# Layer 0's tables in tiles of their own, ten clears moved into the front's loop, and the destination logits' scan moved into layer 3's edge phase

## The chip, the cores and the metric

The kernel runs on one core of a Trainium2 chip. The metric is the device time of one execution in microseconds (us); the median of the runs is compared. Lower is better. The engines are called as the profile calls them: PE (TensorE), DVE (VectorE), ACT (ScalarE), POOL (GpSimd) and SP (SyncE). SP, ACT and POOL each issue DMA transfers on a queue of their own (q1, q10 and q0), and all three queues run on the same 16 DMA engines.

## What is computed

Four graph layers run over 12,500 nodes with 128 features and 200,000 edges that are sorted by destination. Each layer normalizes the nodes, applies a ReLU and adds the layer's result to `x`:

```
h = relu(layernorm(x)); x = x + L0(h)   # L0: e = leaky(src[s] + dst[d]); softmax over the edges of d, 4 heads, with self loops
h = relu(layernorm(x)); x = x + L1(h)   # L1: relu(sum over a source's edges of (lin(h)[d] + edge_attr_64 @ W + b))
h = relu(layernorm(x)); x = x + L2(h)   # L2: radial basis of the distance, an MLP gives a filter; sums by destination, MLP
h = relu(layernorm(x)); x = x + L3(h)   # L3: logit = leaky(al[s] + ar[d]) + edge_attr_16 @ W_e; softmax by destination
```

`al` and `ar` are four numbers a node, one for each head.

## The kernel before, in words

The edges are padded to 200,704 and lie as 128 partitions x `S` = 1568 slots, so that each partition holds a run of sorted edges. An edge phase works through them in 56 chunks of `JC` = 28 slots: 14 turns of 4 chunks with 4 row buffers `R`. In every chunk POOL gathers one row for each slot with 28 indirect DMAs of 128 rows (L1158), and DVE scales the rows and adds them up slot by slot (L1203). SP stores the running sums, loads the next source indices (`sidx`, L1070), and loads what else the chunk needs. The phases are separated by a barrier of all engines, and the queues of a phase are waited for before it ends.

Values that belong to a destination are spread over that destination's edges by a fill: a DRAM buffer with a row per edge is cleared, POOL scatters each node's row to the first of its edges, and DVE then copies it forward over the slots of the same destination (`keep` is 1 where a slot has the destination of the slot before it).

**Front phase.** It takes the nodes in `NG` = 14 groups of 7 x 128. In one turn DVE normalizes group `g` (`norm`), PE transposes and multiplies, ACT squares, takes the root and evicts, and DVE writes the two tables of layer 0 for the group before (`table`, L393 to L401): for each node 128 features and 4 scores, once as a source (`tab0s`) and once as a destination (`tab0d`). Both halves lie in one tile `tab[q]` of 264 floats a node, and SP stores each half by itself (L252, L253), 132 floats a node. There are three such tiles in turn. SP waits for all stores at the phase's end (L261). In the same turns ACT issues clears of `spread`, the buffer of 132 floats for every edge: there are 4 x 14 = 56 clears of 1848 KB, each from a tile of zeros (`clear`, L1885). ACT issues two in each turn, one at its start and one at its end.

**Layer 0's edge phase.** ACT issues the other 28 clears first. POOL gathers the rows of chunks 0 and 1 (56 indirect DMAs), waits until all 56 clears have landed (`k.cleared`), scatters the 98 columns of `tab0d` to `spread` (L1170), and goes on with the gathers of chunks 2 and 3. SP loads the first chunk of `spread` into `F` only after all scatters have landed (L1100, then L1076), and DVE's fill of it (L985) begins the work on chunk 0.

**Fill phase.** For layer 3 only the four `ar` of a destination are needed for each edge, and the node phase before has scattered them to `starts` (4 floats for every edge). A phase of its own turns them into `k.AR`: SP loads all of `starts` into `z` (L1817, 3136 KB), POOL then replaces each partition's first slot by the value of that partition's first destination (L1823), and DVE runs four scans over the 1568 slots, one for each head (L1829), which write `k.AR` as head by slot.

**Layer 3's edge phase.** SP issues four index loads, then the edge attributes `eft` of chunks 0 and 1 (L1078). POOL starts its gathers when the first indices are in. DVE waits for chunk 0's 28 gathers and for PE's scores, and adds `k.AR` in its first operation on the chunk (L1238).

## Time and profile before

| | |
|---|---|
| median of 3 runs | 10536.11 us (10534.25 to 10547.55) |
| profiled execution | 10540.08 us, span 10538.3 us |
| busy, share of the span | POOL 73%, DVE 55%, PE 52%, PE weight load 42%, ACT 21% |
| DMA | 1376.60 MB, 131 GB/s over the span; q0 24.7%, q1 21.6%, q10 2.5% of the 16 engines' time |
| ACT's clears | 56 of 1848 KB, 105.98 MB, all of q10 |

The shares are means over the whole program. The phases have different limits: the front lies in the first 278 us, layer 0's edge phase begins there, and layer 3's begins at 8357 us. Times in the rows count from the span's start. POOL's busy time is one indirect DMA after another, and between two of them the profile shows 0.3 us that it calls issue. The DMA share of a window is the time that packets took, divided by the time of 16 engines; where several queues are served at once it can pass 1.

### The profile page before, as it was taken

The page shows a single profiled execution, that of the slowest core. Times are in us where ns is not written, and L with a number is a line of the kernel's source. Part 1 is how long each engine was busy: PE and PEld are TensorE (multiplying, and loading weights), DVE is VectorE, ACT ScalarE, POOL GpSimd, SP SyncE. Part 2 cuts the span into 40 slices and gives each one's busy share as a digit, 9 for nine tenths or more (in the row PEclk, how much of TensorE's full clock was granted, in tenths as well). Part 3 has the DMA queues.
Part 4 walks back from the last instruction along what each step waited for, and adds up shares of the span by engine and source line. Part 5 has one row for each costly group of instructions (what it writes and reads, how often), then busy time and mean ns, then how long its engine had stood idle before and what let it go on. Part 6 is the DMA issues. An engine that isn't in the chain of part 4 may idle for free. (4 is left out here: it accounts for less than half of the span.)

```text
span 10538.3 us, 101524 instructions
## 1 busy us (share of the span) xinstructions
PE 5441.3 (52%) x26343; PEld 4445.3 (42%) x26343; DVE 5845.6 (55%) x14795; ACT 2255.3 (21%) x4309; POOL 7717.3 (73%) x6982
## 2 busy tenths in 40 slices
PE   6056656554475555555551276667676433333330
PEld 5056656553364444444441243434343333333330
DVE  8078777776564444444441745554554354545555
ACT  2011111112343333333331133333322200000003
POOL 3477777776688888888888077777777677777775
PEclk7577777776555555555555556665656655555555
DMA  9655555554465555555554533434343244444442
GB/s 320 273 191 199 192 191 192 191 175 128 106 110 88 89 89 89 89 88 88 88 88 36 197 119 123 129 121 131 121 129 92 66 113 120 113 120 113 120 113 85
DMA packets 600450, 1376.60 MB, mean 131 GB/s; under 512 B 172454, under 2 KB 429323, under 8 KB 548851
## 3 DMA queue, kind: packets, MB, share of 16 engines
q0 software_dynamic: 400176, 461.91, 24.7%
q1 hardware_dynamic: 191850, 805.43, 21.6%
q10 hardware_dynamic: 8064, 105.98, 2.5%
q14 instruction: 318, 2.60, 0.1%
q8 instruction: 42, 0.69, 0.0%
HBM read 737.57 MB, written 635.23 MB: 130 GB/s over the span
## 5 line engine op out<-in xcount | busy, mean ns | idle before, releaser
L1158 POOL DMA_INDIRECT e_row<-tab,e_sidx x3136 | 2987.9, 953 | 1226.6 <-issue 955.1
L1540 POOL DMA_INDIRECT by_src<-e_sums,e_to x1568 | 2488.2, 1587 | 522.8 <-issue 373.7
L1158 POOL DMA_INDIRECT e_row<-tab0s,e_sidx x1568 | 1507.6, 962 | 486.4 <-issue 477.6
L1203 DVE SCALAR_TENSOR_TENSOR e_row<-e_row,e_kb 128x132 f32<-128x132 f32 (+1 forms) x4536 | 1621.3, 357 | 162.5 <-DVE e_row L1203 0.2
L1409 PE MATMUL e_scp<-wet,e_eft 16*128 16x4 f32 x3136 | 677.5, 349 | 1289.2 <-DMA e_eft<-in_edge_attr_T 1289.2
L1700 PE MATMUL e_sps<-e_f,e_same 128*128 128x128 f32 x3136 | 769.4, 427 | 1110.4 <-issue 1067.9
L1379 PE MATMUL e_eT<-ident,e_row 128*128 128x128 f32 x3136 | 706.8, 311 | 1029.8 <-DMA e_row<-tab0s,e_sidx 619.1
L1409 PEld LDWEIGHTS e_scp<-wet,e_eft 16*128 16x128 f32 x3136 | 672.8, 327 | 1294.1 <-issue 671.2
L1700 PEld LDWEIGHTS e_sps<-e_f,e_same 128*128 128x128 f32 x3136 | 706.9, 330 | 1151.5 <-issue 1094.2
L985 DVE SCALAR_TENSOR_TENSOR e_f<-e_f,e_kb 128x132 f32<-128x132 f32 x3018 | 1077.9, 357 | 109.3
L1379 PEld LDWEIGHTS e_eT<-ident,e_row 128*128 128x128 f32 x3136 | 545.5, 218 | 1033.6 <-issue 934.7
L1612 DVE TENSOR_TENSOR e_dup<-e_same,before 128x512 f32<-128x512 f32 x385 | 264.6, 687 | 1163.7 <-ACT e_same L1652 1160.9
L1685 PE MATMUL e_vps<-we,e_attr 65*128 65x128 f32 x3136 | 804.3, 437 | 0.0
L1685 PEld LDWEIGHTS e_vps<-we,e_attr 65*128 65x128 f32 x3136 | 689.8, 324 | 169.5 <-issue 110.5
L1649 ACT ACTIVATE e_same<-e_bps,e_scol 128x128 f32<-128x128 f32 x1568 | 447.7, 369 | 1355.5 <-POOLq L1539 1110.8
L1436 PE MATMUL e_wps<-fw,e_u 128*128 128x128 f32 x3136 | 686.5, 387 | 0.0
L1380 PE MATMUL e_eT<-ident,e_f 128*128 128x128 f32 x3136 | 669.5, 299 | 0.0
L1436 PEld LDWEIGHTS e_wps<-fw,e_u 128*128 128x128 f32 x3136 | 587.2, 280 | 143.3 <-issue 143.3
L1419 PE MATMUL e_zps<-e_rbf,fw 51*128 51x512 f32 x784 | 573.3, 861 | 29.4 <-ACT e_rbf L1317 29.4
L1328 ACT ACTIVATE e_rT<-e_eT 128x512 f32<-128x512 f32 x392 | 234.1, 597 | 1459.9 <-PE e_eT L1380 1449.4
L1380 PEld LDWEIGHTS e_eT<-ident,e_f 128*128 128x128 f32 x3136 | 541.2, 216 | 0.0
L1331 ACT ACTIVATE e_wx<-e_df 128x112 f32<-128x112 f32 x112 | 30.0, 268 | 2276.9 <-DVE e_df L1258 2276.9
(309 smaller groups left out, 7709.7 us busy)
## 6 DMA issues: line engine op xcount, KB each, us to landing
rows<-e_row SPq DMA_DIRECT2D x110, 1904.0 KB
e_f<-spread SPq DMA_DIRECT2D x112, 1848.0 KB, 7.7
spread<-zero_rows ACTq DMA_DIRECT2D x56, 1848.0 KB
rows<-e_row SPq DMA_DIRECT2D x55, 1792.0 KB, 6.7
e_attr<-in_edge_attr_T SPq DMA_DIRECT2D x56, 896.0 KB, 11.3
e_row<-tab,e_sidx POOLq DMA_INDIRECT x3136, 2.5
by_src<-zero_rows SPq DMA_DIRECT2D x98, 480.0 KB
n_part<-by_src SPq DMA_DIRECT2D x98, 448.0 KB, 6.3
```

What stands on the lines that cost most here:

```text
L985: self.ch.link(self.v.scalar_tensor_tensor(out=self.F[:, j, :], in0=prev, scalar=self.kb[:, j:j + 1], in1=self.F[:, j, :], op0=ALU.mult, o ...
L1158: pool.indirect_dma_start(R[q][:, j, 0:GC], None, table, bass.IndirectOffsetOnAxis(ap=sidx[q][:, j:j + 1], axis=0)).then_inc(tail_in[j // ...
L1203: ch.link(v.scalar_tensor_tensor(out=rq[:, j, 0:SUM], in0=prev, scalar=kb[q][:, j:j + 1], in1=rq[:, j, 0:SUM], op0=ALU.mult, op1=ALU.add))
L1379: pe.matmul(o, R[q][:, 4 * b + j, 0:D], k.ident[:, :], start=True, stop=False)
L1380: mm = pe.matmul(o, F[z][:, 4 * b + j, 0:D], k.ident[:, :], start=False, stop=True)
L1409: mm = pe.matmul(scp[z][:, j * HEADS:(j + 1) * HEADS], eft[z][:, j * P:(j + 1) * P], k.wet[:, :], start=True, stop=True)
L1419: pe.matmul(ring(zps, q * NB + b), k.fw1[lo:lo + 51, :], rbf[q % 2][lo:lo + 51, at:at + 512], start=True, stop=True).then_inc(z_ready, 1)
L1436: mm = pe.matmul(ring(wps, q * NB + b, j), u[:, (4 * b + j) * P:(4 * b + j + 1) * P], k.fw2[:, :], start=False, stop=(j == 3))
L1540: pool.indirect_dma_start(k.by_src[j % SUMS], bass.IndirectOffsetOnAxis(ap=to[q][:, j:j + 1], axis=0), sums[q][:, j, :], None, compute_op= ...
L1649: a1 = act.activation(same[z][:, j, :], bps[z][:, j * P:(j + 1) * P], ACT.Square, bias=scol[:, 4 * b + j:4 * b + j + 1], scale=-1.0)
L1685: mm = pe.matmul(vps[z][:, j * P:(j + 1) * P], attr[w][0:65, (4 * b + j) * P:(4 * b + j + 1) * P], k.we[0:65, :], start=True, stop=True)
L1700: mm = pe.matmul(sps[z][:, j * D:(j + 1) * D], same[z][:, j, :], F[w][:, 4 * b + j, 0:D], start=True, stop=True)
```

## The change

Three edits:

- **Tables.** The tile `tab[q]` becomes two tiles `tabs[q]` and `tabd[q]` of 132 floats a node. DVE's operations stay the same in number and shape, and so do the two stores of a group; what a store reads is now one run of 7 x 132 floats in each partition instead of seven runs.
- **Clears.** From turn 3 to turn 12 of the front ACT issues three clears in a turn instead of two. So 38 of the 56 are issued in the front, and 18 at the start of layer 0's edge phase.
- **Logits.** The fill phase is gone. In layer 3's edge phase SP loads `starts` into `AR` right behind its four index loads and ahead of the edge attributes, POOL gathers the first destinations' values into a tile `first` ahead of its edge gathers, and DVE, once both are in, copies `first` over slot 0 and scans `AR` in place, head by head. `AR` now lies slot by head, so the scans write, and the chunk's first operation reads, every fourth float.

```diff
@@ front_phase, tiles
-    TW = 264
...
-        tab = [ph.sb(f"tab{q}", [P, GT, TW]) for q in range(3)]
+        tabs, tabd = ([ph.sb(f"{x}{q}", [P, GT, 132]) for q in range(3)] for x in ("tabs", "tabd"))
@@ front_phase, SyncE
-                sp.dma_start(k.tab0s.rearrange("(p t) c -> p t c", t=NT)[:, group(g), :], tab[q][:, :, 0:132]).then_inc(tab_out[q], 16)
-                sp.dma_start(k.tab0d.rearrange("(p t) c -> p t c", t=NT)[:, group(g), :], tab[q][:, :, 132:264]).then_inc(tab_out[q], 16)
+                sp.dma_start(k.tab0s.rearrange("(p t) c -> p t c", t=NT)[:, group(g), :], tabs[q][:, :, :]).then_inc(tab_out[q], 16)
+                sp.dma_start(k.tab0d.rearrange("(p t) c -> p t c", t=NT)[:, group(g), :], tabd[q][:, :, :]).then_inc(tab_out[q], 16)
@@ front_phase, VectorE, table(g)
-                ch.step(v.tensor_tensor(tb[:, :, 132:260], pc[:, :, D:2 * D], bc_mid(k.b0[:, D:2 * D], GT), ALU.add))
+                ch.step(v.tensor_tensor(td[:, :, 0:D], pc[:, :, D:2 * D], bc_mid(k.b0[:, D:2 * D], GT), ALU.add))
...
@@ front_phase, ScalarE
+            clears = [2 * g + max(0, min(g - 3, 10)) for g in range(NG + 1)]
             for g in range(NG):
-                k.clear(act, 2 * g)
+                k.clear(act, clears[g])
...
-                k.clear(act, 2 * g + 1)
+                for n in range(clears[g] + 1, clears[g + 1]):
+                    k.clear(act, n)
@@ edge_phase, tiles
         if layer == 3:
+            AR, first = ph.sb("AR", [P, S, HEADS]), ph.sb("first", [P, HEADS])
+            ar_in, first_in, ar_filled = ph.sem("ar_in"), ph.sem("first_in"), ph.sem("ar_filled")
@@ edge_phase, SyncE
             for q in range(BUFS):
                 load_idx(q, bass.ds(q * JC, JC))
+            if layer == 3:
+                sp.dma_start(AR[:, :, :], k.starts[0:k.EP, :].rearrange("(p s) c -> p s c", s=S)).then_inc(ar_in, 16)
@@ edge_phase, GpSimd
+            if layer == 3:
+                pool.indirect_dma_start(first[:, :], None, k.ar_tab, bass.IndirectOffsetOnAxis(ap=k.first_dst[:, 0:1], axis=0)).then_inc(first_in, 16)
@@ edge_phase, VectorE
+            if layer == 3:
+                v.wait_ge(ar_in, 16)
+                v.wait_ge(first_in, 16)
+                ch.link(v.tensor_copy(AR[:, 0, :], first[:, :]))
+                for h in range(HEADS):
+                    v.tensor_tensor_scan(out=AR[:, :, h], data0=k.keep[:, 0:S], data1=AR[:, :, h], initial=0.0,
+                                         op0=ALU.mult, op1=ALU.add).then_inc(ar_filled, 1)
+                v.wait_ge(ar_filled, HEADS)
...
-                    ch.link(v.tensor_tensor(sc[:, :, :], rq[:, :, 128:132].rearrange("p j h -> p h j"), k.AR[:, :, bass.ds(at, JC)], ALU.add))
+                    ch.link(v.tensor_tensor(sc[:, :, :], rq[:, :, 128:132].rearrange("p j h -> p h j"), AR[:, bass.ds(at, JC), :].rearrange("p j h -> p h j"), ALU.add))
@@ edge_phase, ScalarE
-                for n in range(2 * k.NG, 4 * k.NG):
+                for n in range(2 * k.NG + 10, 4 * k.NG):
                     k.clear(act, n)
@@ fill_phase, removed whole
-def fill_phase(nc, k):
-
-    S = k.S
-    with Phase(nc, "fill") as ph:
-        z = ph.sb("z", [P, S, HEADS])
...
-            sp.dma_start(z[:, :, :], k.starts[0:k.EP, :].rearrange("(p s) c -> p s c", s=S)).then_inc(z_in, 16)
...
-            pool.wait_ge(z_in, 16)
-            pool.indirect_dma_start(z[:, 0, :], None, k.ar_tab, bass.IndirectOffsetOnAxis(ap=k.first_dst[:, 0:1], axis=0)).then_inc(first_in, 16)
...
-            v.wait_ge(first_in, 16)
-            for h in range(HEADS):
-                v.tensor_tensor_scan(out=k.AR[:, h, :], data0=k.keep[:, 0:S], data1=z[:, :, h], initial=0.0,
-                                     op0=ALU.mult, op1=ALU.add).then_inc(filled, 1)
@@ gnn_program
-        k.AR = sb("AR", [P, HEADS, k.S])
-        fill_phase(nc, k)
         edge_phase(nc, k, a, 3)
```

The first place is ACT at the end of the front and the start of layer 0's edge phase; `spread<-zero_rows` is a clear. Before:

```order
L1885 DMA spread<-zero_rows 128x3696 x2
L504 ACTIVATE front_sq<-front_cen 128x896
L506 ACTIVATE front_v<-front_v 128x7
L508 ACTIVATE front_hT<-front_psA 128x896
L510 ACTIVATE front_rT<-front_psA,front_bsum 128x896
L517 ACTIVATE front_sign<-front_fine,front_half_up 128x196 x7
L1885 DMA spread<-zero_rows 128x3696
L521 ACT_TABLE_LOAD
L521 ACTIVATE front_misc<-front_misc 128x1568
L87 UNCONDITIONAL_BRANCH
L1305 UNCONDITIONAL_BRANCH
L1885 DMA spread<-zero_rows 128x3696 x28
```

Now:

```order
L1875 DMA spread<-zero_rows 128x3696 x3
L504 ACTIVATE front_sq<-front_cen 128x896
L506 ACTIVATE front_v<-front_v 128x7
L508 ACTIVATE front_hT<-front_psA 128x896
L510 ACTIVATE front_rT<-front_psA,front_bsum 128x896
L517 ACTIVATE front_sign<-front_fine,front_half_up 128x196 x7
L1875 DMA spread<-zero_rows 128x3696
L522 ACT_TABLE_LOAD
L522 ACTIVATE front_misc<-front_misc 128x1568
L87 UNCONDITIONAL_BRANCH
L1321 UNCONDITIONAL_BRANCH
L1875 DMA spread<-zero_rows 128x3696 x18
```

Ahead of the last turn stand three clears instead of two (so it is behind ten turns), and 18 instead of 28 stand ahead of the edge phase's loop.

The second place is POOL between the last scatters of the node phase and layer 3's gathers. Before:

```order
L702 DMA starts<-n_tab,start_row 213248x4 x28
L87 UNCONDITIONAL_BRANCH
L90 ISA
L1819 UNCONDITIONAL_BRANCH
L1823 DMA fill_z<-ar_tab,first_dst 128x4
L87 UNCONDITIONAL_BRANCH
L90 ISA
L1146 UNCONDITIONAL_BRANCH
L1158 DMA e_row<-tab,e_sidx 128x132 x112
```

Now:

```order
L703 DMA starts<-n_tab,start_row 213248x4 x28
L87 UNCONDITIONAL_BRANCH
L90 ISA
L1151 UNCONDITIONAL_BRANCH
L1154 DMA e_first<-ar_tab,first_dst 128x4
L1165 DMA e_row<-tab,e_sidx 128x132 x112
```

One end of a phase (L87, L90) is gone, and the small gather stands right ahead of the edge gathers.

The third place is DVE at the start of layer 3's edge phase. Before:

```order
L1829 SCALAR_TENSOR_TENSOR AR<-keep,fill_z 128x1568 x4
L87 UNCONDITIONAL_BRANCH
L1176 UNCONDITIONAL_BRANCH
L1179 MEMSET last 128x132
L1181 MEMSET last 128x4
L1297 UNCONDITIONAL_BRANCH
L1297 ISA
L1217 COPY e_kb<-keep 128x29
```

Now:

```order
L1186 MEMSET last 128x132
L1188 MEMSET last 128x4
L1209 COPY e_AR<-e_first 128x4
L1211 SCALAR_TENSOR_TENSOR e_AR<-keep,e_AR 128x1568 x4
L1313 UNCONDITIONAL_BRANCH
L1313 ISA
L1233 COPY e_kb<-keep 128x29
```

The four scans stand behind the phase's first operations and ahead of the loop over the chunks; a copy of 4 columns is new.

## Rows read from the trace of the kernel before

**Rows 1.** The page, costliest groups: the edge gathers of layer 0 on GpSimd; busy time, mean ns, idle before.

```profile
L1158 POOL DMA_INDIRECT e_row<-tab0s,e_sidx x1568 | 1507.6, 962 | 486.4 <-issue 477.6
```

**Rows 2.** Waits from 0 to 700 us: engine line waited for, us in total, times, longest.

```profile
DVE e_f L985 <- DMA e_f<-spread: 273.7, 1, 273.7
...
POOL spread L1170 <- DMA spread<-zero_rows: 69.8, 1, 69.8
...
DVE front_s L356 <- ACT front_sq L504: 15.3, 11, 4.4
```

**Rows 3.** Timeline around layer 0's start: start us, us, engine, line, operation, idle before.

```profile
277.83 32.91 ACTq L1885 DMA_DIRECT2D spread<-zero_rows  x14
...
357.00 0.94 POOL L1158 DMA_INDIRECT e_row<-tab0s,e_sidx  x1 [0.30 <-issue]
...
427.78 1.00 POOL L1170 DMA_INDIRECT spread<-e_f,start_row  x1 [69.83 <-DMA spread<-zero_rows]
```

**Rows 4.** Windows: engines' busy us and counts, PE's clock, DMA share, GB/s.

```profile
20.00:103.00 83.00, 61.61 (x567) 50.59 (x568) 67.52 (x123) 25.34 (x49) 37.88 (x40) 0.79 0.98 339
103.00:278.00 175.00, 122.70 (x915) 100.16 (x913) 144.49 (x252) 55.25 (x109) 55.66 (x56) 0.70 0.94 308
...
360.00:420.00 60.00, 0.00 (x0) 0.00 (x0) 0.00 (x0) 1.28 (x1) 0.00 (x0) 0.50 1.01 426
```

**Rows 5.** DMA queues from 278 to 428 us, ScalarE's: packets, MB, share of 16 engines.

```profile
q10 hardware_dynamic: 4032, 52.99, 84.4%
```

**Rows 6.** DMA queues, SyncE's: from 268 to 279 us, then from 206 to 222 us.

```profile
q1 hardware_dynamic: 1836, 0.95, 47.1%
...
q1 hardware_dynamic: 1874, 0.97, 28.6%
```

**Rows 7.** The same from 2780 to 2790 us: one store of layer 1's table, tab<-n_tab.

```profile
q1 hardware_dynamic: 144, 0.47, 11.8%
```

**Rows 8.** ScalarE's clear issued at 293.1 us, and the timeline from 300 to 400 us.

```profile
L1885 ACTq DMA_DIRECT2D spread<-zero_rows x1: 17672/17672/17672, 293.1 to 293.1; - x1
...
293.08 92.02 ACTq L1885 DMA_DIRECT2D spread<-zero_rows  x15
```

**Rows 9.** ScalarE's timeline in the front: the clears between two turns, twice.

```profile
213.40 0.85 ACTq L1885 DMA_DIRECT2D spread<-zero_rows  x2
...
229.26 0.82 ACTq L1885 DMA_DIRECT2D spread<-zero_rows  x2
```

**Rows 10.** The front's end, 255 to 300 us: SyncE's last wait, VectorE's last operation.

```profile
SPq L261 <- DMA tab0d<-front_tab: 6.6, 1, 6.6
...
273.26 1.79 DVE L495 SCALAR_TENSOR_TENSOR cut<-front_misc 128x1568 f32<-128x1568 f32 x1
```

**Rows 11.** Timeline of the fill phase and of layer 3's first chunk, 8300 to 8412 us.

```profile
8330.24 0.35 SPq L1817 DMA_DIRECT2D fill_z<-starts  x1
8340.56 0.98 POOL L1823 DMA_INDIRECT fill_z<-ar_tab,first_dst  x1 [18.27 <-DMA fill_z<-starts]
8342.85 13.37 DVE L1829 TENSOR_TENSOR_SCAN AR<-keep,fill_z 128x1568 f32<-128x1568 f32 x4 [36.73 <-DMA fill_z<-ar_tab,first_dst]
...
8357.27 1.77 SPq L1070 DMA_DIRECT2D e_sidx<-in_src  x4
...
8359.87 0.96 POOL L1158 DMA_INDIRECT e_row<-tab,e_sidx  x1 [18.32 <-DMA e_sidx<-in_src]
...
8363.72 24.05 PE L1409 MATMUL e_scp<-wet,e_eft 16*128 16x4 f32 x112 [51.25 <-DMA e_eft<-in_edge_attr_T]
...
8396.33 0.35 DVE L1238 TENSOR_TENSOR e_sc<-e_row,AR 128x112 f32<-128x112 f32 x1 [38.39 <-DMA e_row<-tab,e_sidx]
```

**Rows 12.** Waits of GpSimd, 540 to 2500 us; of GpSimd and VectorE, 8350 to 10400 us.

```profile
POOL e_row L1158 <- issue: 460.8, 1512, 0.3
...
POOL e_row L1158 <- issue: 477.5, 1567, 0.3
...
DVE e_sc L1238 <- DMA e_row<-tab,e_sidx: 829.9, 56, 38.4
```

More of the change, by code:

```diff
@@ L386, in table @@
                 q = g % 2
-                tb = tab[g % 3]
+                ts, td = tabs[g % 3], tabd[g % 3]
                 pc = psC[:, 0:GT * 256].rearrange("p (t c) -> p t c", c=256)
@@ L392, in table @@
                     v.wait_ge(tab_out[g % 3], g // 3 * 32)
-                ch.step(v.tensor_tensor(tb[:, :, 0:D], pc[:, :, 0:D], bc_mid(k.b0[:, 0:D], GT), ALU.add))
-                ch.step(v.tensor_tensor(tb[:, :, 132:260], pc[:, :, D:2 * D], bc_mid(k.b0[:, D:2 * D], GT), ALU.add))
+                ch.step(v.tensor_tensor(ts[:, :, 0:D], pc[:, :, 0:D], bc_mid(k.b0[:, 0:D], GT), ALU.add))
+                ch.step(v.tensor_tensor(td[:, :, 0:D], pc[:, :, D:2 * D], bc_mid(k.b0[:, D:2 * D], GT), ALU.add))
                 v.wait_ge(self_ps, g + 1)
-                ch.step(v.tensor_tensor(tb[:, :, 128:132], sc[:, :, 0:4], bc_mid(bsc[:, 0:4], GT), ALU.add))
+                ch.step(v.tensor_tensor(ts[:, :, 128:132], sc[:, :, 0:4], bc_mid(bsc[:, 0:4], GT), ALU.add))
                 if g == 10:
@@ L400, in table @@
                 ch.step(v.tensor_tensor(k.sself[:, group(g), :], sc[:, :, 8:12], bc_mid(bsc[:, 8:12], GT), ALU.add))
-                v.tensor_tensor(tb[:, :, 260:264], sc[:, :, 4:8], bc_mid(bsc[:, 4:8], GT), ALU.add).then_inc(tab_ready, 1)
+                v.tensor_tensor(td[:, :, 128:132], sc[:, :, 4:8], bc_mid(bsc[:, 4:8], GT), ALU.add).then_inc(tab_ready, 1)
             def edges():
@@ L1804, in _ @@
             v.tensor_tensor(row[:, D:132], row[:, D:132], dg[:, 1, 0:HEADS], ALU.add).then_inc(fixed, 1)
-def fill_phase(nc, k):
-    S = k.S
-    with Phase(nc, "fill") as ph:
-        z = ph.sb("z", [P, S, HEADS])
-        z_in, first_in, filled = ph.sem("z_in"), ph.sem("first_in"), ph.sem("filled")
-        block = ph.block()
-        @block.sync
-        def _(sp):
-            sp.dma_start(z[:, :, :], k.starts[0:k.EP, :].rearrange("(p s) c -> p s c", s=S)).then_inc(z_in, 16)
-        @block.gpsimd
-        def _(pool):
-            pool.wait_ge(z_in, 16)
-            pool.indirect_dma_start(z[:, 0, :], None, k.ar_tab, bass.IndirectOffsetOnAxis(ap=k.first_dst[:, 0:1], axis=0)).then_inc(first_in, 16)
-        @block.vector
-        def _(v):
-            v.wait_ge(first_in, 16)
-            for h in range(HEADS):
-                v.tensor_tensor_scan(out=k.AR[:, h, :], data0=k.keep[:, 0:S], data1=z[:, :, h], initial=0.0,
-                                     op0=ALU.mult, op1=ALU.add).then_inc(filled, 1)
 def gnn_program(nc, a):
```

## Prediction

> **What bounds the kernel now.** I first asked the page which engine sets the pace. In layer 0's edge phase POOL issues 1568 gathers of 962 ns, and nearly all of its idle time between them, 477.6 us, is "issue", 0.3 us at a time [rows 1]. The waits say the same of layer 0 from 540 us on (1512 waits, only issue) and of the whole of layer 3 (1567), where DVE waits 829.9 us in 56 chunks for gathered rows [rows 12]. So both edge phases run at POOL's pace, and whatever lets POOL start earlier moves the rest of the program by the same amount. That is the test for each edit: when does POOL start?
>
> At layer 0 it starts twice. The waits up to 700 us show that its first scatter waited 69.8 us for a clear, and that DVE began only when the scatters had been through, after 273.7 us [rows 2]. The timeline gives the times: POOL's 56th gather ends at 357.9, the scatters begin at 427.8 [rows 3]. What holds the clears back is the DMA engines: from 360 us on, with POOL idle too, they are busy with a share of 1.01 and move 426 GB/s [rows 4]. So the path runs through DMA time here, from about 20 us until the last clear lands.
>
> At layer 3 the timeline shows a serial chain before POOL's first edge gather: SP loads `starts`, POOL gathers, DVE scans, and only at 8357.27 are the indices asked for [rows 11].
>
> **The clears.** Ten of 28 leave the edge phase. The 28 took 84.4% of 150 us of DMA time [rows 5], or 4.5 us for one, so ten are worth 45 us, if the front's DMA engines have room for them. Room comes from two places.
>
> First, idle DMA. Against the 1.01 of full engines the front stood at 0.98 for 83 us and 0.94 for 175 us [rows 4]: 2.5 + 12.3 = 14.8 us.
>
> Second, the stores of the tables. The last pair, 0.95 MB in 1836 packets of mostly 528 bytes, used 47.1% of 11 us, which is 5.2 us of all engines; another pair used 28.6% of 16 us, 4.6 us [rows 6]. A store of the same 462 KB from a tile whose rows are whole, layer 1's table, used 11.8% of 10 us in 144 packets [rows 7], so a pair 2.4 us. That is what `tabs` and `tabd` should cost. The saving is 2.2 to 2.8 us a pair; I take the last pair's value, since it ran for the most part alone, as the comparison did: 2.8 x 14 = 39 us (lower end 31).
>
> Room is thus 54 us (46 to 54) for 45. A turn shows it too: it lasts 15.9 us [rows 9], two clears and a pair took 9.0 + 5.2, three and a cheap pair take 13.5 + 2.4, some 2 us more, and ten turns carry over about 20 us against 14.8 of idle and the 8 saved in the first three turns. It is so tight that I leave 3 us of backlog at the front's end (0 to 8). The gain at POOL's wait is 45 - 3 = 42 us, and of the 69.8 us of waiting 28 stay, so POOL's gathers do not become the limit.
>
> For the ends of this term: were the packets of 528 bytes no dearer than whole ones, only the 14.8 us would be gained (lower end, 15). At the upper end there is no backlog, and the last pair lands before DVE's last operation ends at 275.0, where SP's wait of 6.6 us was for it [rows 10]; the next phase began at 277.8 [rows 3], so 1 or 2 us are in it: 46. Two rules of the Trainium skill speak for the lower end, both in DMA: Bandwidth & Descriptors, section Specifications. One has transfers from 512 bytes up at line rate, by which 528 bytes are fast already and the split gives nothing; the stores here say 183 GB/s against some 400. The other puts HBM's limit for a core at about 358 GB/s; the 426 GB/s of clears written to DRAM passes it. By either the term would be near 15.
>
> The third clear costs ACT 0.4 us to issue [rows 9], and it stands between `Sign` and the next `Square`, for which DVE waited in 11 turns, 15.3 us in all [rows 2]. So the front may grow by up to 10 x 0.4 = 4 us. I take nothing for it at POOL's wait: those 4 us are DMA time in which the backlog shrinks, and the scatters wait for the DMA engines' work and not for the front. Where the engines ran dry at the front's end the 4 us would count in full, which I keep for the range. DVE's operations on the tables keep their number and shape, and only their stride changes: nothing either way.
>
> **The fill phase.** SP's first index load moves from 8357.27 to where `starts` was loaded, 8330.24 [rows 11]: 27.0 us, and POOL's first edge gather from 8359.87 to 8332.8. The new gather of `first` (0.98 us and 0.3 of issue) runs from 8330.2 to 8331.5, under the wait for the indices. SP issues `starts` after the four index loads, so those aren't held up.
>
> The work itself stays and has to fit under chunk 0's gathers. `starts` is issued at 8332.0, needed 10.3 us alone, then the copy and the scans, 13.4 us: ready near 8356. DVE's first operation on the chunk is due at 8396.3 - 27.0 = 8369.3, so 13 us are left. The scans now write every fourth float in place; they already read so. Should they take twice as long, DVE would be just in time. Should the load, beside gathers and attributes, do so too, DVE would be 10 us late in chunk 0, which its mean wait of 829.9 / 56 = 14.8 us a chunk [rows 12] swallows, since POOL has four buffers. PE's scores wait for attributes that now come behind 3136 KB: even 10 us later, the first chunk's half of 24.05 us [rows 11] ends near 8356. I take the whole 27 us (ends 25 and 28).
>
> **Sum.** 10540.1 - 42 - 27 = 10471 for the profiled execution. That one was 4.0 us over the median of 10536.11, so on the median 10467. A difference under 0.2%, 21 us, could not be told from none here.
>
> **Rivals.**
>
> 1. The front has no room but its idle 14.8 us. For it: the share of 0.94 leaves little [rows 4], and a pair was measured only beside other transfers. Against: 183 and 400 GB/s for stores of the same size [rows 6, 7]. The two rules above would make this the outcome. Time: 10467 + 27 = 10494. Chance 0.13.
>
> 2. The logits land on the path: DVE's late start in chunk 0 keeps POOL from a buffer later on. For: the load shares the engines with gathers. Against: 14.8 us of slack a chunk. It decides once the scans end over 13 + 14.8 = 28 us late. By the ends above it would be 10 us late, so at worst 10477. Chance 0.04.
>
> 3. Slower than before: ACT's queue fills in the front. In layer 0 the 14th clear in a row held ACT for 17.7 us, and from there on ACT went at the DMA engines' pace, 92.0 us for 15 clears [rows 8]. If the third clear of each of the ten turns stood as long, `Square` and all behind it would be late, the front would end 177 us later, POOL's 69.8 us of waiting would cover part, and the fill gives back 27: 177 - 70 - 27 = 80 slower, 10616. It turns slower from 97 us, 9.7 a turn. Against it: ten or so clears must be outstanding, 45 us of backlog, and I count at most about 15. Chance 0.02. A mild form, 5 to 9 us a turn, or a backlog that also delays the front's last store, would land within 0.2% of before: 0.03.
>
> 4. The edits do as they say, but POOL's start at layer 0 hangs on something else behind the clears (the loads of `tab0d`, also on full engines). For: the row names only the wait that came last. Against: the loads are issued 4 us into the phase, and with less queued ahead they land sooner. It would leave about the fill's gain and half the rest: 10488. Chance 0.03.
>
> **Numbers.** The forecast holds 0.75. Its own range is 10457 to 10480: 46 + 28 at best with some 5 us for the runs' spread, 34 + 25 at worst, or 38 with the 4 us of a longer front. To hold 8 in 10 and the ends of the table stores' price, the range goes on to rival 1 with a few us for the spread: 10457 to 10499. Faster: all but rival 3 and a little of each other for what no row shows, 0.93; same 0.04; slower 0.03.
>
> **What would show it.** The tables' stores should be whole rows: under 2 KB fewer packets by some 25,000, and a pair at about 2.4 us. GpSimd's first scatter should come near 386 instead of 427.8, its wait near 28. ACT's clears in the front should stay under 1.5 us each. The front should end at 277 to 282. The gathers should go on from there with issue alone. At layer 3 the first edge gather should come 2.6 us after the phase's first load, where 29.6 us lie between `starts` and it now, the scans should end before the first chunk's rows are in, and DVE's wait for rows there should stay over 8 us. I am wrong if the wait for the clear stays over 45 us, if the front grows by over 10, or if either edge phase shows POOL waiting for a buffer.

## The result and the profile after

The changed kernel takes 10483.72 us (median of 5 runs, 10479.13 to 10486.38), against 10536.11 us before (5 runs on the same chip): 0.9949 of it, 95% interval 0.9936 to 0.9963, or 52 us less. The forecast was 10467 with a range of 10457 to 10499. So the direction was right and the time lies in the stated range, but 17 of the 69 us are missing, and the forecast's own range, 10457 to 10480, ends 4 us below it: the range reached so far only because it was drawn out to the first rival's time. The profiled execution took 10484.74 us, its span 10482.9 us, 55.4 less than the span before. Where they went can be read at four places.

**Layer 0's start.** Timeline: start us, us, engine, line, operation, idle before.

```profile
286.63 46.76 ACTq L1875 DMA_DIRECT2D spread<-zero_rows  x16
...
297.12 0.94 POOL L1165 DMA_INDIRECT e_row<-tab0s,e_sidx  x1 [8.88 <-DMA e_sidx<-in_src]
...
392.17 1.00 POOL L1177 DMA_INDIRECT spread<-e_f,start_row  x1 [25.44 <-DMA spread<-zero_rows]
```

The scatters begin 35.6 us earlier than in [rows 3], after a wait of 25.4 instead of 69.8 us. But the phase itself begins 8.8 us later, at 286.63 instead of 277.83.

**The front's DMA engines.** Windows: engines' busy us and counts, PE's clock, DMA share, GB/s.

```profile
20.00:103.00 83.00, 62.41 (x567) 51.18 (x568) 67.48 (x123) 25.35 (x49) 37.86 (x40) 0.80 0.91 346
103.00:278.00 175.00, 120.93 (x915) 98.86 (x913) 144.35 (x251) 55.58 (x109) 55.24 (x56) 0.70 0.99 408
...
276.00:280.00 4.00, 0.00 (x0) 0.00 (x0) 0.27 (x1) 0.00 (x0) 0.00 (x0) 0.50 0.82 321
280.00:284.00 4.00, 0.00 (x0) 0.00 (x0) 0.00 (x0) 0.00 (x0) 0.00 (x0) 0.50 0.10 40
284.00:288.00 4.00, 0.00 (x0) 0.00 (x0) 0.23 (x2) 0.00 (x0) 0.70 (x1) 0.50 0.15 64
```

Against [rows 4] the long stretch moves 408 instead of 308 GB/s at nearly full engines; the first 83 us are less full than before (0.91 against 0.98). The last three rows are the barrier between the phases: for 8 us the engines have almost nothing to do. Before, they stood so:

```profile
276.00:280.00 4.00, 0.00 (x0) 0.00 (x0) 0.23 (x2) 0.00 (x0) 0.94 (x1) 0.50 0.44 179
280.00:284.00 4.00, 0.00 (x0) 0.00 (x0) 0.00 (x0) 0.00 (x0) 0.00 (x0) 0.50 0.96 379
284.00:288.00 4.00, 0.00 (x0) 0.00 (x0) 0.47 (x2) 0.00 (x0) 0.00 (x0) 0.50 0.99 411
```

Why the barrier is late: SyncE waits for its last stores before it lets the phase end. The wait of 6.6 us in [rows 10] is now

```profile
SPq L260 <- DMA tab0d<-front_tabd: 14.5, 1, 14.5
```

and the DMA issues from 103 to 278 us (KB each, median us to landing) tell what the stores wait for:

```profile
tab0s<-front_tabs SPq DMA_DIRECT2D x10, 462.0 KB, 10.6
tab0d<-front_tabd SPq DMA_DIRECT2D x10, 462.0 KB, 17.5
```

A store that takes little DMA time lands 10 to 18 us after its issue, because ScalarE's clears lie ahead of it on the same engines: with the same stores and two clears a turn (experiment 2) it lands after 3.3 and 5.0 us, and the last wait is 2.9 us.

**Layer 3's start.** Timeline of GpSimd and VectorE:

```profile
8293.14 1.77 SPq L1073 DMA_DIRECT2D e_sidx<-in_src  x4
8293.46 0.98 POOL L1154 DMA_INDIRECT e_first<-ar_tab,first_dst  x1 [8.64 <-POOLq L91]
...
8295.74 0.95 POOL L1165 DMA_INDIRECT e_row<-tab,e_sidx  x1 [1.30 <-DMA e_sidx<-in_src]
...
8307.55 13.37 DVE L1211 TENSOR_TENSOR_SCAN e_AR<-keep,e_AR 128x1568 f32<-128x1568 f32 x4
8308.23 3.50 POOL L1165 DMA_INDIRECT e_row<-tab,e_sidx  x1 [0.30 <-issue]
...
8312.03 3.01 POOL L1165 DMA_INDIRECT e_row<-tab,e_sidx  x1 [0.31 <-issue]
8315.35 3.01 POOL L1165 DMA_INDIRECT e_row<-tab,e_sidx  x1 [0.30 <-issue]
8318.67 3.01 POOL L1165 DMA_INDIRECT e_row<-tab,e_sidx  x1 [0.30 <-issue]
...
8341.10 0.36 DVE L1254 TENSOR_TENSOR e_sc<-e_row,e_AR 128x112 f32<-128x112 f32 x1 [19.42 <-DMA e_row<-tab,e_sidx]
```

The first edge gather comes 2.6 us after the phase's first load, as planned, and the index loads come 64.1 us earlier than in [rows 11]: 35.6 and 27.0, and 1.5 in the phases between. But from the first gather to VectorE's first operation on chunk 0 it is 45.4 us, where it was 36.5 (8396.33 - 8359.87). The timeline shows why: while VectorE runs its four scans, from 8307.55 to 8320.92, GpSimd completes four gathers, of 3.50, 3.01, 3.01 and 3.01 us; before and after, one takes 0.94. Over 0.94 they hold 2.56 + 3 x 2.07 = 8.8 us. -35.6 - 27.0 - 1.5 + 8.8 = -55.3, which is the change of the span.

**The rest of layer 3.** Waits from 8285 us on, of VectorE and of GpSimd:

```profile
DVE e_sc L1254 <- DMA e_row<-tab,e_sidx: 812.0, 56, 19.4
...
POOL e_row L1165 <- issue: 477.6, 1567, 0.3
```

GpSimd never waits for a buffer, as in [rows 12]: what it loses or gains at the start stays.

### The profile page after: what moved, and what is told of

It reads as the page before. It is cut to its first block and busy times, and to the rows that moved or that the text cites. A ratio compares the mean times of both kernels' runs of the same rounds, so it can differ in the third digit from the quotient of the medians.

```text
span 10482.9 us, 101502 instructions
## 1 busy us (share of the span) xinstructions
PE 5392.0 (51%) x26343; PEld 4422.8 (42%) x26343; DVE 5852.0 (56%) x14796; ACT 2254.3 (22%) x4309; POOL 7724.2 (74%) x6982
## 5 line engine op out<-in xcount | busy, mean ns | idle before, releaser
L1435 PE MATMUL e_zps<-e_rbf,fw 51*128 51x512 f32 x784 | 547.8, 826 | 29.5 <-ACT e_rbf L1333 29.5
```

The costliest lines, as they stand in the source:

```text
L1435: pe.matmul(ring(zps, q * NB + b), k.fw1[lo:lo + 51, :], rbf[q % 2][lo:lo + 51, at:at + 512], start=True, stop=True).then_inc(z_ready, 1)
```

## The experiments

In the first three the parts of the change are taken apart. All of them keep the logits in layer 3's phase. Each diff starts from the changed kernel.

**1. The logits alone** (`e1_logits_only`): tables and clears as before.

```diff
-        tabs, tabd = ([ph.sb(f"{x}{q}", [P, GT, 132]) for q in range(3)] for x in ("tabs", "tabd"))
+        tab = [ph.sb(f"tab{q}", [P, GT, 264]) for q in range(3)]
+        tabs, tabd = [t[:, :, 0:132] for t in tab], [t[:, :, 132:264] for t in tab]
-            clears = [2 * g + max(0, min(g - 3, 10)) for g in range(NG + 1)]
+            clears = [2 * g for g in range(NG + 1)]
-                for n in range(2 * k.NG + 10, 4 * k.NG):
+                for n in range(2 * k.NG, 4 * k.NG):
```

> Only the edit on the logits; tables and clears as before. Both theories of the front: the scatters of layer 0 start at 427.8 us as before (within 2). Theory A (each of the four scans over 1568 slots holds up one of GpSimd's gathers until it ends): the fill phase gives 27.0 us and 8.8 come back in chunk 0, so the kernel is 18 us faster than before (10518), chunk 0's first VectorE operation comes 45 us behind the first gather instead of 36.5, and the excess sits in four gathers of about 3 us. Theory B (the load of starts slows the gathers): the same total, but the slow gathers lie inside the load and not inside the scans. Theory C (the 8.8 us belong to the other two edits): 27 us faster (10509), and no gather over 1.1 us.

**2. Logits and tables** (`e2_tables_logits`): only the second half of that diff, the clears.

> The edit on the logits and the tables in tiles of their own; 28 clears in the front as before. Theory A (stores of whole rows cost half, and the engines then have room): a pair of stores takes 2.3 to 2.6 us of all DMA engines instead of 5, the DMA share from 103 to 278 us falls from 0.94 to about 0.80, the front ends at about 276 to 277 since VectorE then ends last, and the scatters start at 425 to 427; the total is 1 or 2 us under the logits alone (10516). Theory B (528-byte packets were no dearer, only waited longer): share stays near 0.94 and the pair near 5 us.

**3. Logits and clears** (`e3_clears_logits`): only the first half, the tables.

> The edit on the logits and 38 clears in the front, with the tables in one tile as before. Theory A (the room came from the cheap stores): some 30 us of backlog more than with all three edits, so SyncE's last wait in the front grows from 14.5 to 35 or more, the front ends at 300 to 315, and the scatters start at 410 to 420, 20 to 28 us later than with all edits; total 10500 to 10510. Theory B (the tables' form does not matter): scatters at 392 and front's end at 287 as with all edits, total 10484.

Measured, with the changed kernel beside them (medians; scatters and front are read from each timeline, GpSimd's first scatter and ScalarE's first clear of layer 0's phase). The ratios are to the kernel before on the same chip; its median was 10534.9 to 10536.1 on the chips used here.

| | us | ratio to before | first scatter | next phase begins |
|---|---|---|---|---|
| before | 10536.11 | | 427.78 | 277.83 |
| logits | 10517.68 | 0.9981 (0.9972 to 0.9990) | 426.44 | 276.38 |
| + tables | 10518.53 | 0.9983 (0.9974 to 0.9992) | 426.50 | 276.40 |
| + clears | 10498.98 | 0.9964 (0.9950 to 0.9977) | 407.16 | 301.60 |
| + both (the change) | 10483.72 | 0.9949 (0.9936 to 0.9963) | 392.17 | 286.63 |

The logits alone are worth 18.3 us (10535.97 on that chip to 10517.68) and not 27; their longest gather took 3.43 us, and from the first gather to VectorE's first operation it was 45.1 us. The slow gathers lie beside the scans, and the load of `starts` had landed before them, so the load is not what slows them.

The tables alone are worth nothing at GpSimd's wait, though they do what was said of them. The queues of the tables-and-logits kernel, from 268 to 279 us (packets, MB, share of 16 engines), beside [rows 6]:

```profile
q1 hardware_dynamic: 288, 0.95, 21.6%
```

21.6% of 11 us are 2.4 us for the last pair, where it was 5.2. From 103 to 278 us the DMA share of that kernel is

```profile
103.00:278.00 175.00, 122.71 (x915) 100.28 (x913) 144.45 (x253) 55.26 (x109) 55.32 (x57) 0.70 0.80 309
```

0.80 instead of 0.94 at the same 309 GB/s: the freed time stays idle, since nobody issues more.

The clears alone are worth 19.3 us of scatter time, at the price of a front that ends 25 us later. That is the direction of its theory A, with sizes just outside it: the scatters came 3 us and the median 1 us below the stated ranges. SyncE's last wait was 6.4 us and not 35 or more, because the waiting had moved into the issue of the stores (one took 22.1 us to issue). There the stores took 18.7 and 28.1 us to land, and VectorE waited for a free table tile in the front, which it never did before:

```profile
DVE front_tab L393 <- DMA tab0d<-front_tab: 19.5, 2, 11.2
```

With the tables the clears are worth 34.3 us (426.50 to 392.17). So 15 us of the change exist only because both edits were made, at the first scatter as in the medians (10498.98 to 10483.72).

**4. `keep` from PSUM** (`e4_keep_psum`). If the scans hold GpSimd because both their operands come from SBUF, one of them from PSUM should free it. ScalarE copies `keep` there ahead of its loop; everything else is the changed kernel.

```diff
+            keepP, keep_in = ph.ps("keepP", [P, 2048]), ph.sem("keep_in")
...
+                v.wait_ge(keep_in, 1)
-                    v.tensor_tensor_scan(out=AR[:, :, h], data0=k.keep[:, 0:S], ...
+                    v.tensor_tensor_scan(out=AR[:, :, h], data0=keepP[:, 0:S], ...
...
+                act.activation(keepP[:, 0:S], k.keep[:, 0:S], ACT.Copy).then_inc(keep_in, 1)
```

> All edits, and the scans of layer 3 read keep from a copy in PSUM, so that VectorE reads only one operand from SBUF; ScalarE makes the copy at the phase's start. Theory A1 (the scan holds GpSimd up because it reads two operands from SBUF): no gather over 1.1 us, chunk 0's first operation 36.5 us behind the first gather, 8.8 us faster than the change (10475). Theory A2 (any long operation of VectorE on SBUF does it, by its length or its strided write): four gathers of 3 us stay and the time is the change's, 10484.

10477.11 us, ratio 0.9940 (0.9927 to 0.9954). Its timeline, of GpSimd during the scans and of VectorE:

```profile
8310.22 13.37 DVE L1213 TENSOR_TENSOR_SCAN e_AR<-e_keepP,e_AR 128x1568 f32<-128x1568 f32 x4
...
8311.70 0.95 POOL L1166 DMA_INDIRECT e_row<-tab,e_sidx  x1 [0.30 <-issue]
8312.95 0.94 POOL L1166 DMA_INDIRECT e_row<-tab,e_sidx  x1 [0.30 <-issue]
...
8334.42 0.36 DVE L1256 TENSOR_TENSOR e_sc<-e_row,e_AR 128x112 f32<-128x112 f32 x1 [10.20 <-DMA e_row<-tab,e_sidx]
```

The scans take the same 13.37 us, the gathers beside them 0.94 or 0.95 us. The distance from first gather to first operation is 8334.4 - 8298.0 = 36.4 us, as before the change. That is the whole 8.8 us back at this place. The medians show 6.6 of it and the spans 7.1: in this trace layer 3's first gather comes 2.2 us later than in the changed kernel's, which the experiment does not explain.

**5. The scans in pieces** (`e5_pieces`): four pieces of 392 slots for each head, `keep` in SBUF.

```diff
-                for h in range(HEADS):
-                    v.tensor_tensor_scan(out=AR[:, :, h], ...
+                for lo in range(0, S, S // 4):
+                    for h in range(HEADS):
+                        at = slice(lo, lo + S // 4)
+                        v.tensor_tensor_scan(out=AR[:, at, h], data0=k.keep[:, at], data1=AR[:, at, h],
+                                             initial=AR[:, lo - 1, h:h + 1] if lo else 0.0, ...
```

> All edits; each of the four scans of layer 3 cut into four pieces of 392 slots (0.85 us each), keep read from SBUF as in the change. Theory A1 (an operation of VectorE with two SBUF operands holds GpSimd up until it ends, and GpSimd gets in between two of them): the longest gather falls from 3.5 us to under 1.9 us, chunk 0's first operation comes 37 to 41 us behind the first gather instead of 45.4, and the kernel is 4 to 8 us faster than the change. Rival (the total scan time is what GpSimd loses, however it is cut): more gathers are slow, the sum of their excess stays near 8.8 us, and the time is the change's.

10478.55 us, 0.9945 (0.9932 to 0.9959). Seven gathers of 1.43 to 1.69 us in place of four of 3.0 to 3.5, and 40.7 us to VectorE's first operation:

```profile
8302.59 15.18 DVE L1213 TENSOR_TENSOR_SCAN e_AR<-keep,e_AR 128x392 f32<-128x392 f32 x16
...
8304.63 1.45 POOL L1165 DMA_INDIRECT e_row<-tab,e_sidx  x1 [0.30 <-issue]
8306.39 1.60 POOL L1165 DMA_INDIRECT e_row<-tab,e_sidx  x1 [0.31 <-issue]
```

A gather waits out the scan that runs, and gets in between two: shorter instructions lose less, though VectorE is busy for longer. Runs 4 and 5 change only the scans' operand and their length, and the gathers' times follow both.

The next three ask what the late barrier costs.

**6. Six late clears** (`e6_late6`): 34 clears in the turns (no third one in the last of them), and six more once the stores have landed, so that the stores have less ahead of them and something is queued over the barrier.

```diff
-            clears = [2 * g + max(0, min(g - 3, 10)) for g in range(NG + 1)]
+            clears = [2 * g + max(0, min(g - 3, 6)) for g in range(NG + 1)]
...
+            for q in range(3):
+                act.wait_ge(tab_out[q], len(range(q, NG, 3)) * 32)
+            for n in range(clears[NG], clears[NG] + 6):
+                k.clear(act, n)
```

> All edits; of the clears 34 are issued in the front's turns, and six more on ScalarE once the last table stores have landed, ahead of the phase's end; 16 stay in the edge phase. Theory D (10 clears in the turns leave a backlog at 268 us, the last stores wait in it, and the DMA engines then stand idle for some 9 us around the barrier): SyncE's last wait falls from 14.5 us to 3 to 6, the edge phase begins at 277 to 278 instead of 286.6, the engines have work across the barrier, and the scatters start at 384 to 388 instead of 392.2; the kernel is 4 to 8 us faster than the change. Rival (the engines are the limit without a gap; only total DMA work counts): scatters at 391 to 393.

10487.36 us, 0.9955 (0.9941 to 0.9968), scatters at 395.65, 3.5 us later than in the changed kernel. The first half of the expectation came: SyncE's last wait fell to 2.9 us and the engines had work over the barrier. The gain did not, nor did its rival's 391 to 393.

**7. The same 34 without late ones** (`e7_34`): only the first of those two edits.

> All edits; 34 clears in the front's turns, 22 in the edge phase, none late. Theory D: no backlog at the front's end, which comes at 276 to 278, and each clear that stays behind costs its 4.4 us in the edge phase: scatters at 399 to 402, 8 to 10 us later than with 38, the kernel 8 to 10 us slower than the change. Rival (the longer front gives back all that the last four clears gain): scatters at 390 to 393.

10489.63 us, 0.9955 (0.9942 to 0.9969), scatters at 399.32. They lie in the expected range, but only 7 us behind the changed kernel's, and the median is 5.9 us behind it: both were expected to be 8 to 10. So the six late clears gain 3.7 us at the scatters.

**8. Six late clears and `keep` in PSUM** (`e8_psum_late6`): the edits of 4 and 6.

> The change with both repairs: keep in PSUM for the scans, and 34 clears in the turns, six late, 16 in the edge phase. By theories A1 and D the two gains add up: 8.8 + 4 to 8 us under the change, 10464 to 10471, scatters at 384 to 388 and no gather of layer 3 over 1.1 us. If either theory is wrong its gain is missing.

10478.24 us, 0.9945 (0.9932 to 0.9959), scatters at 395.32, no gather beside the scans over 0.95 us. The part of it that lies in layer 3 came, the part in the front did not. The windows of run 6 say where it went:

```profile
60.00:103.00 43.00, 34.63 (x311) 28.36 (x311) 37.51 (x64) 11.94 (x24) 19.78 (x21) 0.71 0.94 359
103.00:190.00 87.00, 64.77 (x546) 53.54 (x545) 76.00 (x133) 27.38 (x55) 33.98 (x35) 0.70 0.98 398
190.00:278.00 88.00, 56.77 (x370) 45.99 (x369) 68.47 (x119) 28.10 (x54) 22.49 (x21) 0.69 0.90 363
```

The gap at the barrier is filled (0.98 or more from 278 on), but with four clears less the turns from 190 us on fall from 1.01 to 0.90, which is 0.11 x 88 = 9.7 us of idle DMA time. I had moved the hole. The next kernels add work where it is missing and take it away nowhere. The rows name those places: before 190 us, and at the barrier.

**9 and 10. Clears behind the last Sin** (`e9_psum_tail3`, `e10_psum_tail6`): the 38 in the turns stay, three or six of the other 18 are issued at the front's end without waiting. Both have `keep` in PSUM.

```diff
             act.activation(dgt[:, :], dgt[:, :], ACT.Sin).then_inc(cut_cos, 1)
+            for n in range(clears[NG], clears[NG] + 3):
+                k.clear(act, n)
...
-                for n in range(2 * k.NG + 10, 4 * k.NG):
+                for n in range(2 * k.NG + 13, 4 * k.NG):
```

> The changed kernel with keep read from PSUM (as in the run that does that alone: scatters at 391.9 us, median 10477) and three of the edge phase's 18 clears issued at the end of the front, right behind the last Sin, waiting for nothing; 15 stay in the edge phase. Theory E (what is left of DMA idle time is 8.8 us at the barrier and 8.3 us in the first 103 us; clears queued ahead of the barrier keep the engines busy across it, and GpSimd's 25 us of waiting cover a front that ends later): the idle time at the barrier goes, the first scatter comes at 383 to 387 us, the median is 10468 to 10472. Rival F (the DMA engines give no more: a gap that is filled in one place opens in another, as with six late clears that waited for the stores): scatters at 391 to 395 us, median 10476 to 10480.

> As the run with three such clears, but six, so that 12 stay in the edge phase. Theory E: no further gain, since three clears (13 us) already cover the barrier; the front ends later only if the phase's end waits for the queue's clears. If it does wait for them, the next phase begins some 13 us later than with three, near 310 us, GpSimd's 56 gathers (70 us) end near 390, and the scatters come at 384 to 393 us; median 10469 to 10479. If it does not wait, scatters as with three within 1 us. Rival F: 391 to 395 us, as with three.

Three: 10471.01 us, 0.9940 (0.9926 to 0.9953), scatters at 387.96. Six: 10468.10 us, 0.9938 (0.9924 to 0.9951), scatters at 387.10. Three and six differ by less than the runs spread, as expected; but the gain over run 4 (391.90) is 3.9 us, between the two theories. The windows of the kernel with three, at its barrier:

```profile
284.00:288.00 4.00, 0.00 (x0) 0.00 (x0) 0.00 (x0) 0.00 (x0) 0.00 (x0) 0.50 1.03 432
288.00:292.00 4.00, 0.00 (x0) 0.00 (x0) 0.00 (x0) 0.00 (x0) 0.00 (x0) 0.50 0.92 389
292.00:296.00 4.00, 0.00 (x0) 0.00 (x0) 0.04 (x1) 0.00 (x0) 0.00 (x0) 0.50 0.17 67
296.00:300.00 4.00, 0.00 (x0) 0.00 (x0) 0.19 (x2) 0.00 (x0) 0.94 (x1) 0.50 0.87 359
```

The clears are not "across" the barrier: SyncE's last stores land only behind them (its last wait is 25.3 us), the phase ends when they are through, and some 4 us of the gap come back after 292 us.

With six, the three further clears lie behind SyncE's last stores: its last wait is 24.1 us and the next phase begins within a microsecond of run 9's. The gap at the barrier is closed, and there is another at the other end, just ahead of the first scatter. The windows of that kernel:

```profile
292.00:296.00 4.00, 0.00 (x0) 0.00 (x0) 0.00 (x0) 0.00 (x0) 0.00 (x0) 0.50 1.00 418
...
380.00:384.00 4.00, 0.00 (x0) 0.00 (x0) 0.00 (x0) 0.00 (x0) 0.00 (x0) 0.50 0.33 114
384.00:388.00 4.00, 0.00 (x0) 0.00 (x0) 0.00 (x0) 0.00 (x0) 0.90 (x1) 0.50 0.04 16
```

From about 382 us to the scatter at 387.1 the share is that of one or two of the 16 engines: most have finished, and GpSimd waits for the last of them. In run 9 the engines stay full until 2 us before the scatter. So what run 10 won at the barrier it lost again by an uneven finish; why the engines finish unevenly there, no run shows.

**11. Third clears from turn 1 on** (`e11_psum_early12_tail3`): 40 in the turns, three behind Sin, 13 in the edge phase.

```diff
-            clears = [2 * g + max(0, min(g - 3, 10)) for g in range(NG + 1)]
+            clears = [2 * g + max(0, min(g - 1, 12)) for g in range(NG + 1)]
```

> Keep in PSUM, third clears in the turns 1 to 12 instead of 3 to 12 (40 in the turns), three more behind the last Sin, 13 in the edge phase. Theory E: the 8.3 us of idle time before 103 us are used too, scatters at 377 to 384 us, up to 8 us earlier than with three clears behind Sin alone, median 10461 to 10470. Against it, as a part of rival F: the front's own loads and stores wait behind the earlier clears, the turns grow by as much as the idle time shrinks, and the scatters come within 1.5 us of the run with three behind Sin alone.

10461.67 us (10458.36 to 10463.19), 0.9929 (0.9916 to 0.9943): the fastest kernel here, 22 us below the changed one. Its windows:

```profile
60.00:103.00 43.00, 34.01 (x305) 27.91 (x306) 37.09 (x63) 12.05 (x24) 20.34 (x21) 0.70 1.01 410
103.00:190.00 87.00, 65.11 (x546) 53.72 (x545) 75.76 (x128) 27.39 (x55) 34.03 (x35) 0.70 1.01 412
```

and in its timeline GpSimd's first scatter:

```profile
378.69 1.00 POOL L1180 DMA_INDIRECT spread<-e_f,start_row  x1 [1.56 <-DMA spread<-zero_rows]
```

From 60 us on the engines are full, against 0.94 and 0.98 in the stretches of run 6, whose first turns are those of the change. Two more clears in early turns bring the scatters 9.3 us forward (387.96 to 378.69), and GpSimd's wait is down to 1.6 us: here its own 56 gathers, which begin at 307.5 us, are the limit. Earlier clears alone can gain only those 1.6 us more. This was theory E's forecast, in the scatters as in the median.

## Why the prediction was right, and where it was not

In short: the direction and the two mechanisms were right; the clears' term was 42 and came to 35.6, inside its own ends, and the fill phase's term was 27 and came to 18.2, outside its ends of 25 and 28. Neither miss alone would carry the time out of the forecast's own range; both together do. That the stated range holds it is owed to rival 1, whose mechanism did not occur.

**What bounds the kernel** held. What is won or lost at GpSimd's first scatter or at its first gather of layer 3 is found in the end time within some 3 us, and in both edge phases GpSimd waits only for issue.

**The tables' stores** held in form: the last pair takes 2.4 us, packets under 2 KB are some 25,000 fewer, and from 103 to 278 us SyncE's queue has 3552 packets where it had 19339. Their worth was over-read. The queues from 0 us to the first scatter, before (to 427.78 us) and in the changed kernel (to 392.17 us), with the same bytes in each:

```profile
q10 hardware_dynamic: 8064, 105.98, 60.5%
q1 hardware_dynamic: 31994, 29.02, 25.3%
q0 software_dynamic: 6576, 13.80, 9.7%
...
q10 hardware_dynamic: 8064, 105.98, 65.3%
q1 hardware_dynamic: 10490, 29.02, 19.3%
q0 software_dynamic: 6576, 13.80, 9.7%
```

With two small queues (0.2%) these are 409.4 and 370.6 us of all 16 engines, so 38.8 us of packets' time are gone, as good as the forecast's 39. But the tables are not all of it. By the same sum it is 407.2 us in run 1, 377.0 in run 2 and 397.4 in run 3: the tables alone take off 30.2 (run 1 to 2) or 26.8 (run 3 to the change), some 2 us a pair and not 2.8, and moving ten clears takes off another 9.8 (run 1 to 3) or 6.4 (run 2 to the change), for which the prediction had no term. Why packets take less time with the clears moved is not shown; where several queues run at once, packets' time is not work alone, as shares above 1 tell. The pair that ran almost alone was not typical; the lower end, 31, was nearer, and that the 39 came out is luck.

Two rules that the prediction weighed can now be set beside runs made for it. The Trainium skill (DMA: Bandwidth & Descriptors, section Specifications) has transfers from 512 bytes at line rate; by that, run 3 and the changed kernel, which differ in the 528-byte runs alone, would take the same time. They differ by 15 us. The same section of the Trainium skill gives about 358 GB/s as a core's share of HBM, a stack's rate divided by two cores. That does not bind this core, which runs alone: the stretch from 190 to 278 us moves 419 GB/s in the fastest kernel.

**The room for ten clears** is the term that failed in size: 42 us forecast, 35.6 measured. The forecast added 39 us of saved stores and 3 of the 14.8 us of idle time. Measured by the queues above, 38.8 us of packets' time are saved, and the engines' idle time up to the first scatter (the stretch less that time) is 427.8 - 409.4 = 18.4 us before and 392.2 - 370.6 = 21.6 now: 3.2 us more, where 3 less were forecast. 38.8 - 3.2 = 35.6. Up to 278 us the idle time did as forecast: (1.01 - 0.91) x 83 + (1.01 - 0.99) x 175 = 11.8 us, 3 less than before. The rest is at the barrier. The prediction counted a backlog of 3 us at the front's end as clears that land later, and not as something that lies ahead of SyncE's last stores, for which the phase's end waits. The last wait grew from 6.6 to 14.5 us, the front ended at 286.6 instead of 277 to 282, and during the barrier nobody issues. By the windows from 276 to 288 us against a share of 1.01, idle time there was (0.57 + 0.05 + 0.02) x 4 = 2.6 us and is (0.19 + 0.91 + 0.86) x 4 = 7.8 us, 5.2 more. About one us of the 3.2 is found at neither place. (The prediction's working by turns takes 15.9 - 14.2 = 1.7 us for 2, so 17 us in ten turns and not 20; its sum does not rest on it.) The prediction had this mechanism in a half sentence of its third rival ("a backlog that also delays the front's last store"), priced as a time within 0.2% of before and with no term for its small form.

Of the rivals: the first, no room but the idle time, is wrong for the change, but describes run 3, whose stores are the old ones: 19.3 us. The second did not occur as told, since GpSimd never waited for a buffer; but the logits' work did cost time on the path, at a place it did not name. The third is out: no clear in the changed kernel's front held ScalarE for more than 1.7 us (the sign set for it was 1.5). The fourth is out too: GpSimd's wait that remains is for the clear, and in run 11, where more clears are issued early, it falls to 1.6 us.

**The fill phase.** The start moved by 27.0 us, the scans kept their 3.4 us each with strided output, they ended 20 us before VectorE's first operation on chunk 0, and VectorE's wait for rows was 19.4 us: all as forecast. The step that failed is the sentence that the scans "fit under chunk 0's gathers". It asked only whether the time suffices and whether the DMA engines are shared. It did not ask whether a VectorE and a GpSimd instruction can run at the same time. At this place the trace before could not show it, because the phases kept the scans and the gathers apart. But it showed both sides elsewhere: in the node phase a scatter waits out an addition whose operands `n_y` and `X` both lie in SBUF, and in layer 3 a multiplication of 3.9 us, whose second operand `e_wx` lies in PSUM, holds no gather beside it. From the timeline before:

```profile
8297.04 1.09 DVE L777 TENSOR_TENSOR X<-n_y,X 128x896 f32<-128x896 f32 x1
8297.14 1.82 POOL L702 DMA_INDIRECT starts<-n_tab,start_row  x1 [0.30 <-issue]
...
8400.31 3.89 DVE L1262 TENSOR_TENSOR e_row<-e_row,e_wx 128x3584 f32<-128x3584 f32 x1 [0.50 <-ACT e_rc L1333]
8401.08 0.94 POOL L1158 DMA_INDIRECT e_row<-tab,e_sidx  x1 [0.30 <-issue]
8402.33 0.94 POOL L1158 DMA_INDIRECT e_row<-tab,e_sidx  x1 [0.30 <-issue]
```

A scatter of the same kind takes 0.96 us when nothing holds it. The price is 8.8 us of 27, and runs 1, 4 and 5 bear the cause out: present with the logits alone, gone with one operand in PSUM, halved with scans a quarter as long.

The gathers grew beside scans whose two operands both come from SBUF, and not beside the same scans with one in PSUM. The Trainium skill states such a rule (SBUF — State Buffer, section SBUF: two separate sides): the port pair that VectorE and GpSimd share is an exclusive lock for a whole instruction, and a VectorE instruction with two SBUF inputs takes it against a GpSimd operation that reads SBUF. The trace agrees, if the indirect DMA counts as such an operation: it reads its row numbers from SBUF, and was held 2.07 to 2.56 us. Short instructions cost next to nothing: beside the 27 running sums of L1203 in layer 3's first chunk before, 0.36 us each and with both inputs in SBUF, the longest gather takes 1.07 us (8404 to 8416 us). Why so little is lost there, no run shows. An estimate made with it would have been 13.4 us of scans less four gathers that still get through, 4 x (0.94 + 0.3) = 5.0, so 8.4 us by [rows 1, 11], and a forecast of 10475 us.

With the measured sizes the sum is 10540.1 - 35.6 - 27.0 - 1.5 + 8.8 = 10484.8 for the profiled execution, which took 10484.74. The 1.5 us came in the phases between, had no term, and stay unexplained; this is the trace's own account and no test of the mechanisms, for which the experiments stand.

What stays open: run 9 against run 4 gained 3.9 of the 8.8 us that its theory gave it, with some 4 seen idle behind 292 us; run 10 closed that gap and gained 0.9 more, with 5 us of a nearly idle finish instead. Whether that finish can be evened out was not tried. A front whose last store is issued ahead of the last turns' clears was not tried.

## What to carry to other kernels

- Freed DMA time is worth nothing until someone issues into it, and extra transfers are worth little until time is freed: here, at the first scatter, the stores alone gave 0, the clears alone 19, both together 34 us. Take the edits apart before one of them is called useless.
- Ask of every transfer queued ahead of a barrier what small store has to land behind it. The barrier pays for the queue's length, and while it lasts nothing is issued. Add work to a queue where windows of the profile show it empty (here the first turns, 9.3 us for two clears), not where it is already full.
- "Hidden under the gathers" needs two questions, time and shared ports. If VectorE must work beside GpSimd's indirect DMAs for long, put one of its operands in PSUM, or cut the instruction into pieces. Look first in the trace at hand for an indirect DMA that is longer than its neighbours, and at what VectorE runs beside it.

## What the runs showed of the hardware

- A scan over 1568 slots (3.4 us) with both operands in SBUF holds an indirect DMA on GpSimd until it ends (3.0 to 3.5 us instead of 0.94); with one operand in PSUM it takes as long itself, 3.4 us, and the gathers beside it take 0.94 or 0.95 us (run 4). Beside operations of 0.36 us with both inputs in SBUF a gather took at most 1.07 us.
- Stores of 528-byte runs took 5.2 us of all 16 engines for 0.95 MB where they ran almost alone, the same bytes in runs of 3696 bytes 2.4 us. Over the whole front the difference was some 2 us a pair (runs 1 to 3).
- With expensive stores and three clears a turn, SyncE's issue of a store took up to 22.1 us (run 3), where it takes 0.3 to 1.5 us in the changed kernel. The time shows at the issuing engine, and not as a wait for a semaphore.
- The DMA share alone misleads about room: the stretch from 20 to 103 us was 0.98 full before at 339 GB/s, because small packets keep engines busy: with stores of whole rows and the same clears (run 2) it is 0.90 full at 337 GB/s. From 60 to 103 us the fastest kernel moves 410 GB/s.
